# Edge tiles of 125 rows instead of 128 in a two-layer graph network

**Profile.** How to read it: one execution, slowest core, us unless ns; L and a number is a source line. 1 busy time by engine, 2 the same in 40 slices (tenths; PEclk the granted TensorE clock), 3 DMA queues, 4 the chain that set the end, 5 groups by cost and what they waited for, 6 DMA issues and landing times.

```text
span 3997.0 us, 49797 instructions
## 1 busy us (share of the span) xinstructions
PE 2052.9 (51%) x10314; PEld 1830.2 (46%) x10315; DVE 1485.7 (37%) x5462; ACT 338.4 (8%) x1214; POOL 2981.1 (75%) x3153
## 2 busy tenths in 40 slices
PE   1655556565666666656644444444444444444444
PEld 1655555555565555555633333333333333333433
DVE  7433334343444444444533333333333333333333
ACT  4211111111111111111100000000000000000000
POOL 6777777777777777777757777777777777777776
PEclk9777877777777777787755555555555555555555
DMA  6333333333333333333312222222222222222222
GB/s 180 90 80 80 80 80 85 80 85 80 85 85 85 85 85 85 85 85 85 87 44 53 53 53 53 58 53 58 53 57 58 53 57 58 58 57 57 62 58 55
DMA packets 304049, 287.54 MB, mean 72 GB/s; under 512 B 159596, under 2 KB 250536, under 8 KB 303796
## 3 DMA queue, kind: packets, MB, share of 16 engines
q0 software_dynamic: 100096, 205.00, 19.5%
q1 hardware_dynamic: 177362, 65.95, 6.9%
q10 hardware_dynamic: 26338, 14.43, 1.2%
HBM read 265.90 MB, written 19.25 MB: 71 GB/s over the span
## 4 chain that ended last, share of the span: by engine, by line
POOL 64%; issue 23%; PE 6%; DVE 3%; DMA 3%; POOLq 1%; ACT 0%; DVEq 0%; SPq 0%; ACTq 0%
POOL ring L395 64%; PE bank L918 2%; PE bank L922 2%; DMA ring<-h_table,idx 2%; DMA xs<-in_x 1%; PE bank L954 1%; POOLq L259 0%; PE bank L957 0%; PE bank L958 0%; DVE agg L730 0%; DVE xs L830 0%; DVE SS L650 0%; POOLq L393 0%; PE bank L964 0%; DVE stage L688 0%
## 5 line engine op out<-in xcount | busy, mean ns | idle before, releaser
L918 PE MATMUL bank<-SS,ring 128*128 128x128 f32 x6256 | 1381.0, 391 | 1754.1 <-DMA ring<-g_table,idx 1079.8
L918 PEld LDWEIGHTS bank<-SS,ring 128*128 128x128 f32 x6256 | 1199.0, 286 | 1952.7 <-issue 1598.4
L395 POOL DMA_INDIRECT ring<-g_table,idx x1564 | 1476.3, 944 | 502.3 <-issue 476.0
L395 POOL DMA_INDIRECT ring<-h_table,idx x1524 | 1439.4, 944 | 484.8 <-issue 452.3
L730 DVE TENSOR_TENSOR agg<-agg,bank 128x128 f32 (+1 forms) x1173 | 300.9, 284 | 2194.9 <-PE bank L918 1244.7
L922 PE MATMUL bank<-SS,es 128*66 128x128 f32 x3128 | 557.8, 339 | 0.0
L722 DVE TENSOR_SCALAR SS<-bank,dst_tab,w_tab 128x128 f32<-128x128 f32 x1564 | 531.9, 402 | 27.0 <-issue 16.2
L922 PEld LDWEIGHTS bank<-SS,es 128*66 128x66 f32 x3128 | 501.7, 183 | 0.0
L720 DVE TENSOR_SCALAR SS<-bank,dst_tab 128x128 f32<-128x128 f32 x1564 | 436.4, 339 | 151.5 <-issue 105.5
L495 ACT ACTIVATE es<-ef 128x256 f32<-128x256 f32 x390 | 162.7, 417 | 1381.0 <-DVE agg L730 1318.5
L534 ACT ACTIVATE stage<-agg 128x128 f32 x98 | 21.1, 295 | 1941.3 <-DVE agg L730 1941.3
(11 more groups left out here) (112 smaller groups left out, 513.8 us busy)
## 6 DMA issues: line engine op xcount, KB each, us to landing
ef<-in_edge_attr SPq DMA_DIRECT2D x390, 128.0 KB
ring<-g_table,idx POOLq DMA_INDIRECT x1564, 2.5
ring<-h_table,idx POOLq DMA_INDIRECT x1524
g_table<-gbuf ACTq DMA_DIRECT2D x14, 448.0 KB, 3.1
out_x<-xs ACTq DMA_DIRECT2D x13, 448.0 KB
h_table<-agg SPq DMA_DIRECT2D x2, 1792.0 KB, 8.2
idx<-in_src SPq DMA_DIRECT2D x156, 10.0 KB, 2.0
h_table<-agg SPq DMA_DIRECT2D x1, 1344.0 KB, 6.5
```

Source lines behind the costliest of these rows:

```text
L395: pool.indirect_dma_start(ring[0:rows, u, k * D:(k + 1) * D], None, table[:, :], bass.IndirectOffsetOnAxis(ap=idx[0:rows, u, k:k + 1], axi ...
L918: last = mm(ps[:, 0:P], ring[0:rows, slot, k * D:(k + 1) * D], tiles[0:rows, k, :], start=(k == 0), stop=(k == K - 1))
```

**Timings so far.**

| what | value |
|---|---|
| time, median of two runs | 3995.91 us |
| span of the profiled execution | 3997.0 us |
| GpSimd (POOL) busy | 2981.1 us, 75% |
| TensorE matmul (PE) busy | 2052.9 us, 51% |
| TensorE weight load (PEld) busy | 1830.2 us, 46% |
| VectorE (DVE) busy | 1485.7 us, 37% |
| ScalarE (ACT) busy | 338.4 us, 8% |
| DMA queue q0 (the gathers) | 100096 packets, 205.00 MB, 19.5% of 16 engines |
| DMA queue q1 | 177362 packets, 65.95 MB, 6.9% of 16 engines |

**Reference program.**

```python
# layer 0
h   = relu(layernorm(x))
agg = segment_sum(edge_attr @ w0_edge + h[src], dst, N)
deg = segment_sum(ones(E), dst, N)
x   = x + relu((agg * clip(deg, 1) ** -0.5) @ w0 + b0)
# layer 1: row/col are src/dst followed by one self loop per node, w is edge_weight followed by ones
h    = relu(layernorm(x))
dinv = rsqrt(segment_sum(w, col, N))
xw   = h @ w1
x    = x + relu(segment_sum(xw[row] * (dinv[row] * w * dinv[col])[:, None], col, N) + b1)
```

**Modification.** The tile height R goes from 128 to 125 rows, so a chunk is 500 edges and the edges make 400 whole chunks; the tail chunk and its code are gone, and there are 40 iterations instead of 39. Every tile that has edges in its partitions (`ring`, `idx`, `ef`, `es`, the one-hot matrices, the tables) is used in partitions 0 to 124. The tables of destinations and weights are built from four row groups instead of five.

```diff
     K = 4
-    CH = K * P
+    R = 125
+    CH = K * R
     NC = E // CH
-    TAIL = E - NC * CH
-    TP = TAIL // K
-    NCH = NC + 1
+    assert NC * CH == E
     U = 10
     IT = NC // U
...
     RG = NC // P
     RR = NC - RG * P
+    GR = RG + 1
...
-                sp.dma_start(idx[:, h * HU:(h + 1) * HU, :],
+                sp.dma_start(idx[0:R, h * HU:(h + 1) * HU, :],
                              src[bass.ds((i * U + h * HU) * CH, HU * CH)]
                              .rearrange("(u p k) -> p u k", u=HU, k=K)).then_inc(L.idx_in[h], 16)
...
-                sp.dma_start(ef[:, u % EF, :], edge_attr[bass.ds(c * CH, CH), :]
+                sp.dma_start(ef[0:R, u % EF, :], edge_attr[bass.ds(c * CH, CH), :]
                              .rearrange("(p k) d -> p (k d)", k=K)).then_inc(ef_in[u % EF], 16)
...
                     pool.indirect_dma_start(
-                        ring[0:rows, u, k * D:(k + 1) * D], None, table[:, :],
-                        bass.IndirectOffsetOnAxis(ap=idx[0:rows, u, k:k + 1], axis=0),
+                        ring[0:R, u, k * D:(k + 1) * D], None, table[:, :],
+                        bass.IndirectOffsetOnAxis(ap=idx[0:R, u, k:k + 1], axis=0),
                     ).then_inc(L.got[u], 16)
...
                 with pool.Fori(1, IT) as i:
                     body(i)
-                gathers(L, table, IT, 0, TP, added)
...
-                dve.wait_ge(rows_in, 8 * 16)
+                dve.wait_ge(rows_in, 4 * 16)
...
-                for g in range(5):
+                for g in range(GR):
                     nc.vector.tensor_scalar(rows_d[:, g, :], rows_d[:, g, :], mn[:, g:g + 1], None, ALU.subtract
                                             ).then_inc(rows_d_ok, 1)
...
-                        last = nc.vector.tensor_scalar(dest[:, k, :], iota, d, w, ALU.is_equal, ALU.mult)
+                        last = nc.vector.tensor_scalar(dest[0:R, k, :], iota[0:R, :], d, w, ALU.is_equal, ALU.mult)
...
-                    last = mm(ps[:, 0:P], ring[0:rows, slot, k * D:(k + 1) * D], tiles[0:rows, k, :],
+                    last = mm(ps[:, 0:P], ring[0:R, slot, k * D:(k + 1) * D], tiles[0:R, k, :],
                               start=(k == 0), stop=(k == K - 1))
```

More of the change, by code:

```diff
@@ L35, in gnn_two_layers @@
     K = 4
-    CH = K * P
+    R = 125
+    CH = K * R
     NC = E // CH
-    TAIL = E - NC * CH
-    TP = TAIL // K
-    assert TP * K == TAIL and 0 < TP < P
-    NCH = NC + 1
+    assert NC * CH == E
     U = 10
@@ L66, in gnn_two_layers @@
     RR = NC - RG * P
+    GR = RG + 1
+    assert 0 < RR < P
     EPS = 1e-5
@@ L78, in gnn_two_layers @@
         xs = sb("xs", [P, NB, D])
-        dst_tab = sb("dst_tab", [P, K, NCH])
-        w_tab = sb("w_tab", [P, K, NCH])
+        dst_tab = sb("dst_tab", [P, K, NC + 1])
+        w_tab = sb("w_tab", [P, K, NC + 1])
         ring = sb("ring", [P, U, K * D])
@@ L112, in gnn_two_layers @@
         pre = SS[:, :, :, :].rearrange("p a k n -> p (a k n)")
-        mn, mx, packed = pre[:, 0:5], pre[:, 5:10], pre[:, 10:15]
-        span, extra = pre[:, 15:20].bitcast(i32), pre[:, 20:25].bitcast(i32)
+        mn, mx, packed = (pre[:, n * GR:(n + 1) * GR] for n in range(3))
+        span, extra = (pre[:, n * GR:(n + 1) * GR].bitcast(i32) for n in (3, 4))
         iota_i = pre[:, P:2 * P].bitcast(i32)
@@ L117, in gnn_two_layers @@
         weT = pre[:, 3 * P:3 * P + DE]
-        packed_row = pre[0:1, 512:512 + NCH].bitcast(i32)
-        least_row = pre[0:1, 512 + NCH:512 + 2 * NCH]
-        least = [pre[0:1, 1296:1296 + NM + PAD], pre[0:1, 1296 + NM + PAD:1296 + 2 * (NM + PAD)]]
+        packed_row = pre[0:1, 512:512 + NC].bitcast(i32)
+        least_row = pre[0:1, 512 + NC:512 + 2 * NC]
+        LEAST = 512 + 2 * NC
+        least = [pre[0:1, LEAST:LEAST + NM + PAD], pre[0:1, LEAST + NM + PAD:LEAST + 2 * (NM + PAD)]]
         group_i = pre[0:1, 448:448 + NM].bitcast(i32)
-        group_s = pre[0:1, 25:25 + NM].bitcast(i32)
+        group_s = pre[0:1, 5 * GR:5 * GR + NM].bitcast(i32)
         ln = stage[:, :, :, :].rearrange("p g a n -> p (g a n)")
@@ L126, in gnn_two_layers @@
         v0, r0, q0, u0, scale0, shift0 = (ln[:, (6 + n) * NB:(7 + n) * NB] for n in range(6))
-        lx = ln[:, 12 * NB:12 * NB + 12 * U * K]
+        lx = ln[0:R, 12 * NB:12 * NB + 12 * U * K]
         stats_x = lx[:, 0:6 * U * K].rearrange("p (t s) -> p t s", s=6)
         vx, rx, qx, ux, scale_x, shift_x = (lx[:, (6 + n) * U * K:(7 + n) * U * K] for n in range(6))
-        RL = 5 * CH
+        RL = GR * CH
         assert 2 * RL <= NP
-        rows_w = agg[:, 1, 0:RL].rearrange("p (g e) -> p g e", g=5)
-        rows_d = agg[:, 1, RL:2 * RL].rearrange("p (g e) -> p g e", g=5)
-        rows_di = agg[:, 1, RL:2 * RL].bitcast(i32).rearrange("p (g e) -> p g e", g=5)
+        rows_w = agg[:, 1, 0:RL].rearrange("p (g e) -> p g e", g=GR)
+        rows_d = agg[:, 1, RL:2 * RL].rearrange("p (g e) -> p g e", g=GR)
+        rows_di = agg[:, 1, RL:2 * RL].bitcast(i32).rearrange("p (g e) -> p g e", g=GR)
         hbuf = agg[:, 0, 0:NB * P].rearrange("p (b d) -> p b d", d=D)
@@ L173, in gnn_two_layers @@
         tab_ok = sem("tab_ok")
+        tab_pad = sem("tab_pad")
         dchain = sem("dchain")
@@ L349, in _ @@
                     ef_load(i * U + u, u)
-            load_idx_tail(L0)
             for u in range(IL, U):
                 ef_load((IT - 1) * U + u, u)
-            sp.wait_ge(es_ready, 2 * (NC - EF + 1))
-            sp.dma_start(ef[0:TP, 0, :], edge_attr[NC * CH:E, :].rearrange("(p k) d -> p (k d)", k=K)
-                         ).then_inc(ef_in[0], 16)
             def body1(i):
@@ L360, in body1 @@
                     if isinstance(i, int):
-                        load_idx(L1, i, h, lambda u: [(L0.got[u], 16 * K * (IT + (u == 0)))])
+                        load_idx(L1, i, h, lambda u: [(L0.got[u], 16 * K * IT)])
                     else:
@@ L365, in _ @@
             loop(sp, IT, body1)
-            load_idx_tail(L1)
         @block.gpsimd
@@ L372, in _ @@
             for rows in (rows_di, rows_w):
-                pool.memset(rows[:, RG:RG + 2, :], 0).then_inc(rows_zero, 1)
+                pool.memset(rows[:, RG:GR, :], 0).then_inc(rows_zero, 1)
+            for tab in (dst_tab, w_tab):
+                pool.memset(tab[:, :, NC:NC + 1], 0.0).then_inc(tab_pad, 1)
             pool.memset(ident[:, :], 0.0).then_inc(ident_ok, 1)
@@ L385, in _, with gathers @@
                                base=-DE, pattern=[[-1, 2]], channel_multiplier=1).then_inc(pick_ok, 1)
-            def gathers(L, table, i, u, rows, added):
+            def gathers(L, table, i, u, added):
                 c = i * U + u
@@ L402, in _ @@
             for u in range(U):
-                gathers(L0, x, 0, u, P, 2)
+                gathers(L0, x, 0, u, 2)
             def zero_batch(g):
@@ L429, in body @@
                     for u in range(U):
-                        gathers(L, table, i, u, P, added)
+                        gathers(L, table, i, u, added)
                 if first == 0:
@@ L450, in table @@
                 act.wait_ge(tab_t, n + 1)
-                act.activation((dst_tab, w_tab)[n // K][:, n % K, :], tr[n % 2][:, 0:NCH], ACT.Copy
+                act.activation((dst_tab, w_tab)[n // K][0:R, n % K, 0:NC], tr[n % 2][0:R, 0:NC], ACT.Copy
                                ).then_inc(tab_ok, 1)
@@ L459, in _ @@
                 act.dma_start(rows[0:RR, RG, :], a[RG * P * CH:NC * CH].rearrange("(c e) -> c e", c=RR)
[L460 to L463, removed]
                               ).then_inc(rows_in, 16)
@@ L494, in edge_cols @@
                 act.wait_ge(ef_in[u % EF], 16 * (i * (U // EF) + u // EF + 1))
-                act.activation(es[:, u % ES, :, 0:DE], ef[:, u % EF, :].rearrange("p (k d) -> p k d", k=K),
+                act.activation(es[0:R, u % ES, :, 0:DE], ef[0:R, u % EF, :].rearrange("p (k d) -> p k d", k=K),
                                ACT.Copy).then_inc(es_ready, 1)
[L497 to L505, removed]
+                act.activation(es[0:R, u % ES, :, DE + 1:DX], w_tab[0:R, :, bass.ds(c, 1)], ACT.Copy
                                ).then_inc(es_ready, 1)
@@ L555, in _ @@
                     t = u * K + k
-                    row = ring[:, u, k * D:(k + 1) * D]
-                    act.activation(row, row, ACT.Relu, bias=shift_x[:, t:t + 1], scale=scale_x[:, t:t + 1]
+                    row = ring[0:R, u, k * D:(k + 1) * D]
+                    act.activation(row, row, ACT.Relu, bias=shift_x[0:R, t:t + 1], scale=scale_x[0:R, t:t + 1]
                                    ).then_inc(normed, 1)
@@ L576, in _ @@
                 loop(act, IT, body)
[L577 to L580, removed]
             act.wait_ge(out_done, (NG + 1) * 16)
@@ L631, in least_dst @@
                 dve.wait_ge(meta_t, 1)
-                link(nc.vector.tensor_copy(packed_row, gt[0][0:1, 0:NCH]))
+                link(nc.vector.tensor_copy(packed_row, gt[0][0:1, 0:NC]))
```

(43 more changed lines are left out.)

**Estimate beforehand.** GpSimd's gathers were taken to bound both edge loops. 3996 us + 90 for 72 more gathers - 0 to 9 for shorter ones - 2 in the preamble gave 4075 to 4084, taken as 4081 us, range 4062 to 4105.

**After the run.** The edit cost 23.4% of the run time.

The kernel became slower by almost a quarter: 4933.06 us (4932.1 to 4934.02) against 3995.91 us, a ratio of 1.234 with a 95% interval of 1.231 to 1.238. That is 937 us more, where 85 were forecast.

The account below looks back on a forecast made before the run.

Parts of the forecast that it names:

- What bounds the kernel: Both edge loops: GpSimd bounds them, with gathers about 1.248 us apart; TensorE and VectorE only follow.
- The 72 additional gathers cost 90 us: Edge loops: 1,600 gathers per layer instead of 1,564, 36 more in each, 72 x 1.248 = 90 us, all on the path.
- What a shorter gather gives back, 0 to 9 us: Edge loops: 3 rows less save 0.003 us per gather, 9 us over 3,200, or nothing if cost goes by row blocks.
- That the unevenness might matter: Gathers in both loops: 125 doesn't divide over 16 DMA engines, which could make each gather cheaper or slow gathers or transfers.
- a way to be faster: GpSimd's gathers: descriptors for fewer engines, a gather falls by a tenth, kernel about 3700 us; chance of faster 0.10.
- Its slower case: Edge loops: the unevenness slows each gather or the transfers; 0.05 us more for each gather would make 4240 us.
- Transfers land well inside the ring: Edge loops: transfers land 2.5 us after issue, far inside a ring of ten slots.
- Small terms: Outside the loops: preamble loses perhaps 2 us; time after layer 1's last gather stays near 13 us.

**Why the prediction was wrong.**

- **What bounds the kernel: right.** It said that the edge loops go at the pace at which GpSimd issues gathers, and that all else follows. After the change the gathers still run with gaps of 0.30 us, and 926 of the additional 935 us lie between first and last gathers of the two layers.
- **The 72 additional gathers cost 90 us: right, confirmed by a run.** With the chunks of 500 edges kept and gathers of 128 rows put back, the kernel took 4085.42 us, 87 over the kernel before.
- **What a shorter gather gives back, 0 to 9 us: this is the step that failed.** The prediction compared gathers of 80 and 128 rows (0.90 and 0.94 us) and read the difference as one of rows, 1 ns each, so that 125 had to cost what 128 does or a little less. Instead 125 rows cost 265 ns more. A gather's rows are dealt out in equal shares, as many as the greatest divisor of the row count that is no more than 16. 128 rows are 16 shares of eight, 80 rows 16 shares of five, but 125 rows are 5 shares of 25: the packets of one gather went from 16 of eight rows to 15 of eight and five of one. GpSimd's time for a gather goes with the rows in one share: gathers of twelve row counts, run alone, took from 0.838 us with one row in a share to 2.538 with 127. Read that way the same rows of the trace before give (944 - 897) / 3 = 15.7 ns for each row of a share, and for 25 rows 0.944 + 17 x 0.0157 = 1.211 us; 1.209 were measured. The number was there, divided by the wrong count.
- **The main cause of the outcome** is that each gather takes GpSimd 1.209 us instead of 0.944, over 3,200 gathers 848 us of the 937; the 72 additional gathers are the rest. Putting 128-row gathers back alone removed 848 us; making gathers of 125 rows in the kernel before, with all else as it was, added 816; and gathers of 126 rows in the same place, 14 shares of nine, took 0.996 us each and 4158.2 us in all.
- **That the unevenness might matter: named, but with the wrong sign first and too small.** The prediction saw that 125 doesn't divide over 16 engines and took from it mainly a way to be faster, fewer engines to write for, with a gather a tenth cheaper and 3700 us in all. (A tenth of 0.944 us gives 3780 or so; 3700 needs some 0.12 us.) Gathers by themselves show the opposite: 128 rows 0.944 us, 126 rows 0.98, 125 rows 1.19, 124 rows 1.28, 122 rows 1.66, 127 rows 2.54. None of these counts with fewer shares was cheaper than 128 rows, and the engines without a share got packets too: 80 for each gather of 125 rows against 32. Its slower case (0.05 us more for each gather, 4240 us) had the right kind of mechanism at a fifth of the size, and the range left it out. The rule on shares is in the Trainium skill, page "DMA: Bandwidth & Descriptors", section "Why a DMA increments its semaphore by 16 and not by 1": apart from some direct copies issued from GpSimd, the number of engines is the largest up to 16 that divides the slowest dimension of both sides, with the example that 127 partitions go to one. The packet counts of these runs agree with it for gathers: 15 packets of eight rows and five of one for 125 rows, 14 of eight and 14 of one for 126.
- **Transfers land well inside the ring: right.** The landing went from 2.5 to 3.4 us, which ten slots hide: the gap between gathers stayed at 0.30 us. With rows of a quarter of the length, gathers of 127 rows landed 2.5 us earlier and took GpSimd the same 2.54 us, and those of 125 rows the same 1.19, so the cost lies on the issuing side and is not a wait for the data. What GpSimd does in it, no run shows.
- **Small terms.** The preamble was to lose 2 us and grew by 7.2. With 128-row gathers put back it was 1.3 shorter than before, near the forecast, so the slower gathers are behind the other 8.5. It isn't simply 40 x 0.265 = 10.6 us: with 125-row gathers in the kernel before it grew by only 1.2, and why these two differ is open. The time after the last gather was to stay near 13 us; it was 14.3 before and 15.7 after.

**What to carry to other kernels.**

Where GpSimd's gathers set the pace, choose the number of rows for each by its divisors. Of the counts tried near 128 the multiples of 16 were the cheapest, and a count that seems rounder for the problem (125 for 200,000 edges) cost 28% more for each gather, while padding it to 128 with three useless rows brought back the 0.944 us. When the price of a new size is taken from two sizes in a trace, ask first whether they and the new one are of the same kind, here all multiples of 16 against one that is not. Even with its best gathers this change would have lost 2%, because the cost of a gather is nearly all fixed (0.82 of 0.94 us) and 9 chunks more in each layer are 36 gathers more.

**What the runs showed of the hardware that was not expected.**

- GpSimd takes some 0.82 us for an indirect DMA and 13.5 to 15 ns for each row of one share, not for each row of the gather, from 838 ns for 16 rows to 2538 ns for 127. The size of the rows, 512 or 128 bytes, changed no median by more than 2 ns.
- The eleven engines that get no share of a 125-row gather still get four small packets more each (three of 32 bytes, one of 4), so the queue went from 32 packets to 80 for each gather. They are as many pieces of 4 bytes as a share has rows: with rows of 128 bytes they came as one packet of 100 bytes, 25 x 4, for each of the eleven.
- TensorE's granted clock was 0.77 of full speed in the edge loop of layer 0 before and 0.63 after, between its two levels of 1.2 and 2.4 GHz. Before, chunks came about 5.0 us apart (4 x 1.248), after 6.06. Its busy time rose by 257 us for only 2% more chunks. In layer 1, where it has less work for each chunk, it was granted 0.51 both before and after. The loops took no longer than their gathers at 1.514 us from start to start, so this cost next to nothing here. That a slower supplier could slow a kernel whose TensorE follows closely is an inference that no run here tests. The windows (columns: window, length, then busy us and count of PE, PEld, DVE, ACT, POOL, clock, DMA share, GB/s) of layer 0's loop after:

```profile
108.00:2468.00 2360.00, 1418.62 (x6996) 1280.32 (x6995) 753.49 (x3036) 268.83 (x989) 1884.30 (x1559) 0.63 0.28 68
```

and of the same loop before:

```profile
101.00:2004.00 1903.00, 1183.85 (x6847) 1071.97 (x6846) 735.62 (x2982) 263.85 (x971) 1438.47 (x1523) 0.77 0.32 84
```
